# The first expert network sorted by expert into tiles of 128 tokens

### Which function is being tuned?

```python
# L0: 1024 tokens xf, 256 features, E = 8 experts of 176, K = 2 of them per token, shared part of 352
probs = softmax(xf @ gate_w.T)
weights, indices = top_k(probs, 2)
weights = weights / weights.sum(-1, keepdims=True)
combine = einsum('tk,tke->te', weights, one_hot(indices, 8))
h = silu(einsum('td,edh->teh', xf, w_gate)) * einsum('td,edh->teh', xf, w_up)
out = einsum('teh,ehd,te->td', h, w_down, combine)
sh = silu(xf @ shw_gate) * (xf @ shw_up) @ shw_down
out = out + sigmoid(xf @ shgate_w)[:, None] * sh
x = x + out
# the next conditioning: ek = exp(min(k, 30)), ekv = ek * v, both known from the start of the kernel
# forward and backward scans over 256 steps: a = a * decay + ekv_t ; b = b * decay + ek_t
num = nf + nb - ekv + euk * vf
den = df + db - ek + euk
base = sigmoid(r) * num / max(den, 1e-08)
```

### Which lines change?

L0's network takes the form of L3's: the choices are sorted by expert into 23 tiles of 128, each tile is gathered, turned, put through the gate/up and down products of its one expert, and placed in memory; at the end the two rows of each token are read back, scaled by their gates, added and turned back. The expert products are single f32 products. The shared part stays dense, 3 chunks. The next conditioning is broken into 48 VectorE steps, two beside each tile, and into one group of four GpSimd additions and products beside every third tile. Gate table, rank, plan and the first two chunks of weights are loaded during the stage before.

```diff
-    l0_weights = ExitStack()
+    sorted_tiles, l0_weights = ExitStack(), ExitStack()
+    sorted_early = {n: sorted_tiles.enter_context(nc.sbuf_tensor("L0" + n, shape, F32)) for n, shape in
+                    (("wgate", [P, CH, NE + 1]), ("rank", [P, 8, NE]), ("plan", [P, PLAN]), ("wgu", [P, 2, 2 * C]))}
+    sorted_early["loaded"] = sem("sorted_loaded")
...
+                for n, source in (("wgate", "L0_gate"), ("rank", "rank"), ("plan", "plan")):
+                    sp.dma_start(sorted_early[n][:], io[source]).then_inc(sorted_early["loaded"], 16)
+                for ch in range(2):
+                    sp.dma_start(sorted_early["wgu"][:, ch, :], io["L0_w"][ch][:, 0:2 * C]).then_inc(sorted_early["loaded"], 16)
...
-    def stage_moe(l, name):
...
+    def stage_sorted(l, name, early):
+        NCH = L0_CHUNKS
+        ET, JW = 2 * NT // P + NE - 1, 24
+        GU, DN = CH * 2 * EH, 2 * C
+        PER = GU + DN
+        RING = 4
+        EXTRA = {0: (2, 1)}
+        WEIGH, SPLIT_WDN, SPLIT_DN = (1, 3, 6), (2, 3, 5), {8: 0, 12: 1, 16: 2}
...
+            @block.sync
+            def _(sp):
+                def load_expert(e):
+                    sp.dma_start(we[:, e * PER:(e + 1) * PER], io[name + "_we"][e]).then_inc(s["ld_late"], 16)
+                sp.wait_ge(s["gu_low"], 1)
+                sp.dma_start(wgu[:, 0, :], io[name + "_w"][2][:, 0:2 * C]).then_inc(s["ld_gu2"], 16)
+                for e in range(LATE):
+                    load_expert(e)
+                for ch in range(NCH):
+                    sp.dma_start(wdn[:, ch, :], io[name + "_w"][ch][:, 2 * C:3 * C]).then_inc(s["ld_dn0"], 16)
+                sp.wait_ge(s["tok_stored"], 16)
+                for e in range(LATE, NE):
+                    load_expert(e)
+                sp.dma_start(w1[:, :, :], io["l1_w1"]).then_inc(ld_w1, 16)
+                for n in range(RING):
+                    sp.wait_ge(s[f"placed{n}"], 16 * len(range(n, ET, RING)))
+                for q in range(4):
+                    for k in range(2):
+                        first = k * NT + 2 * q * P
+                        sp.dma_start(rows[k][:, 2 * q:2 * q + 2, :],
+                                     chosen_dram[first:first + 2 * P, :].rearrange("(a p) d -> p a d", p=P)) \
+                            .then_inc(s[f"back{q}"], 16)
+            @block.gpsimd
+            def _(pool):
+                def gather(j):
+                    need(pool, s["xt_done"], j - RING + 1)
+                    pool.indirect_dma_start(out=xrows[:, j % RING, :], out_offset=None, in_=tok_dram,
+                                            in_offset=bass.IndirectOffsetOnAxis(ap=tokeni[:, j:j + 1], axis=0),
+                                            bounds_check=NT - 1, oob_is_err=False).then_inc(s[f"gathered{j % RING}"], 16)
+                def place(j):
+                    pool.wait_ge(s["eo_ready"], j + 1)
+                    pool.indirect_dma_start(out=chosen_dram, out_offset=bass.IndirectOffsetOnAxis(ap=sloti[:, j:j + 1], axis=0),
+                                            in_=eo[:, j % RING, :], in_offset=None,
+                                            bounds_check=2 * NT - 1, oob_is_err=False).then_inc(s[f"placed{j % RING}"], 16)
+                pool.memset(h[:, :, EH:C], 0.0).then_inc(s["cleared"], 1)
+                for ch in range(NCH):
+                    pool.wait_ge(s["gu_high"], ch + 1)
+                    pool.tensor_tensor(wgu_lo[:, ch % 2, :], wgu[:, ch % 2, :], wgu_hi[:, ch % 2, :],
+                                       ALU.subtract).then_inc(s["gu_low"], 1)
+                def next_sums(i):
+                    k = i % 2
+                    pool.wait_ge(euk_ready, turn_of(l + 1, i) + 1)
+                    pool.wait_ge(scans_ready, turn_of(l + 1, i) + 1)
+                    pool.tensor_tensor(sums[:, k, :, :], scans[:, k, :, 0, :], scans[:, k, :, 1, :], ALU.add)
+                    pstep.link(pool.tensor_tensor(terms[:, k, 0, :], euk[:, i, :], part(fside, i), ALU.mult))
+                    pool.tensor_tensor(sums[:, k, 0, :], sums[:, k, 0, :], terms[:, k, 0, :], ALU.add)
+                    pool.tensor_tensor(sums[:, k, 1, :], sums[:, k, 1, :], euk[:, i, :], ALU.add).then_inc(sums_ready, 1)
+                pool.wait_ge(s["tok_stored"], 16)
+                pool.wait_ge(s["tokeni_ready"], 1)
+                for j in range(RING):
+                    gather(j)
+                pool.wait_ge(s["sloti_ready"], 1)
+                for n in range(ET):
+                    if n + RING < ET:
+                        gather(n + RING)
+                    if n >= 2:
+                        place(n - 2)
+                    if n % 3 == 1:
+                        next_sums(n // 3)
+                place(ET - 2)
+                place(ET - 1)
+            @block.scalar
+            def _(act):
...
+                def tile_high(j):
+                    act.wait_ge(s["xt_done"], j + 1)
+                    need(act, s["egu_done"], j - 1)
+                    act.activation(xt[:, j % 2, :], ps_x[:, 0:C], ACT.Identity).then_inc(s["xt_ready"], 1)
+                def tile_silu(j):
+                    act.wait_ge(s["egu_done"], j + 1)
+                    need(act, s["ht_done"], j - 1)
+                    act.activation(h[:, j % 2, 0:EH], ps_e[:, 0:EH], ACT.Silu).then_inc(s["esilu_done"], 1)
+                def inner_high(j):
+                    act.wait_ge(s["ht_done"], j + 1)
+                    need(act, s["eo_done"], j - 1)
+                    act.activation(ht[:, j % 2, :], ps_h[:, 0:C], ACT.Identity).then_inc(s["ht_ready"], 1)
+                def tile_out(j):
+                    act.wait_ge(s["eo_done"], j + 1)
+                    need(act, s[f"placed{j % RING}"], 16 * (j // RING))
+                    act.activation(eo[:, j % RING, :], ps_o[:, 0:C], ACT.Identity).then_inc(s["eo_ready"], 1)
...
+                for c in range(CH):
+                    act.wait_ge(uk_ready, turn_of(l + 1, NB * c) + NB)
+                    x = euk[:, NB * c:NB * (c + 1), :]
+                    act.activation(x, x, ACT.Exp).then_inc(euk_ready, NB)
...
+                for n in range(ET + 2):
+                    if n < ET:
+                        tile_silu(n)
+                    if n + 2 < ET:
+                        tile_high(n + 2)
+                    if 1 <= n <= ET:
+                        inner_high(n - 1)
+                    if n in EXTRA:
+                        silu(*EXTRA[n])
+                    if n >= 2:
+                        tile_out(n - 2)
+                    if n in SPLIT_WDN:
+                        dn_split(SPLIT_WDN.index(n))
+                    if n in SPLIT_DN:
+                        inner_split(SPLIT_DN[n])
...
+            @block.vector
+            def _(dve):
...
+                def tile_product(j):
+                    dve.wait_ge(s["esilu_done"], j + 1)
+                    x = h[:, j % 2, 0:EH]
+                    dve.tensor_tensor(x, x, ps_e[:, EH:2 * EH], ALU.mult).then_inc(s["eprod_ready"], 1)
+                def next_piece(op):
+                    if op < 4:
+                        i, step = 0, op + 1
+                    else:
+                        i, step = (op + 2) // 6, (op + 2) % 6 + 1
+                    if i == NP:
+                        step = op % 2 + 5
+                    if step <= 4:
+                        piece_scan(dve, l + 1, i, i % 2, step)
+                    else:
+                        i -= 1
+                        piece_quotient(dve, l + 1, i, i % 2, step - 5)
...
+                product(2, 0)
+                for n in range(ET + 2):
+                    if n < ET:
+                        tile_product(n)
+                    if n < 24:
+                        next_piece(2 * n)
+                        next_piece(2 * n + 1)
+                    if n in EXTRA:
+                        product(*EXTRA[n])
+                    if n in WEIGH:
+                        weigh(WEIGH.index(n))
+                    if n - 4 in SPLIT_WDN:
+                        dn_split(SPLIT_WDN.index(n - 4))
+                    if n - 1 in SPLIT_DN:
+                        inner_split(SPLIT_DN[n - 1])
+                def combine(q):
+                    dve.wait_ge(s["scaled"], q + 1)
+                    for j in (2 * q, 2 * q + 1):
+                        ins = dve.scalar_tensor_tensor(out=rows[0][:, j, :], in0=rows[1][:, j, :], scalar=gates[:, 8 + j:9 + j],
+                                                       in1=rows[0][:, j, :], op0=ALU.mult, op1=ALU.add)
+                    ins.then_inc(s["y_ready"], 1)
+                for n in range(4):
+                    dve.wait_ge(s["down_done"], n + 1)
+                    x = quarter(xT, n)
+                    dstep.mark(dve.tensor_tensor(x, x, ps_y[:, n % 2, n // 2, :], ALU.add))
+                for q in range(4):
+                    combine(q)
+                dstep.wait()
+                for n in range(4):
```

(96 more changed lines are left out.)

551 lines of the change are left out of this document (258 added, 293 removed).

### What does the profiler show before the change?

How to read it: one execution, slowest core, us unless ns; L and a number is a source line. 1 busy time by engine, 2 the same in 40 slices (tenths; PEclk the granted TensorE clock), 3 DMA queues, 4 the chain that set the end, 5 groups by cost and what they waited for, 6 DMA issues and landing times. The chain is left out here.

```text
span 1240.2 us, 17262 instructions
## 1 busy us (share of the span) xinstructions
PE 1157.1 (93%) x5876; PEld 821.5 (66%) x5876; DVE 923.9 (74%) x1870; ACT 650.9 (52%) x1523; POOL 538.6 (43%) x457
## 2 busy tenths in 40 slices
PE   7989999999999999999789998999999997688998
PEld 2445656556557776645468885999999983257677
DVE  8967677676766998895645444799999999976544
ACT  3267776767656454744534442544444445823542
POOL 2057767676541322351055442354555541233561
PEclk9989999999998999999989999999999999789999
DMA  2132212121102101520235443111111102033223
GB/s 103 30 85 61 52 43 68 36 61 35 35 1 61 42 27 38 184 90 1 83 113 161 150 130 79 35 35 35 35 35 35 31 1 88 0 139 120 64 72 105
DMA packets 35366, 80.57 MB, mean 65 GB/s; under 512 B 6458, under 2 KB 18544, under 8 KB 32720
## 3 DMA queue, kind: packets, MB, share of 16 engines
q1 hardware_dynamic: 27920, 68.40, 17.8%
q0 software_dynamic: 5280, 8.98, 3.0%
q10 hardware_dynamic: 2080, 2.10, 0.5%
HBM read 60.92 MB, written 9.31 MB: 57 GB/s over the span
## 5 line engine op out<-in xcount | busy, mean ns | idle before, releaser
L196 POOL TENSOR_TENSOR sums<-scans 128x512 f32<-128x512 f32 x56 | 75.0, 1339 | 288.8 <-DVE scans L179 196.5
L604 POOL TENSOR_TENSOR probs<-probs,stats 128x512 f32<-128x512 f32 x64 | 83.7, 1308 | 105.4 <-DVE stats L776 105.4
L666 ACT ACTIVATE probs<-ps_s,stats 128x256 f32<-128x256 f32 (+1 forms) x256 | 104.4, 426 | 29.0 <-DVE stats L770 28.8
L213 DVE RECIPROCAL sums<-sums 128x256 f32<-128x256 f32 x56 | 97.5, 1740 | 13.5 <-POOL sums L201 13.5
L770 DVE CUSTOM_DVE_ANT_0 ps_s<-ps_s,mask 128x256 f32<-128x256 f32 (+1 forms) x256 | 83.3, 387 | 24.5 <-PE ps_s L902 24.2
L201 POOL TENSOR_TENSOR sums<-sums,terms 128x512 f32<-128x512 f32 x56 | 76.1, 1358 | 4.4
L2704 PE MATMUL K_ps_kvp<-K_wqkv_hi,K_xin_hi 128*128 128x256 f32 x256 | 74.7, 292 | 0.0
L878 PE MATMUL ps_p<-xin,wkvq 128*128 128x512 f32 x144 | 70.0, 609 | 4.3 <-ACT qraw L655 2.3
L673 ACT ACTIVATE probT<-ps_t 128x768 f32<-128x768 f32 x64 | 52.2, 816 | 39.9 <-PE ps_t L913 39.9
L2704 PE MATMUL K_ps_kvp<-K_wqkv_lo,K_xin_hi 128*128 128x256 f32 x256 | 72.3, 282 | 0.0
L2704 PE MATMUL K_ps_kvp<-K_wqkv_hi,K_xin_lo 128*128 128x256 f32 x256 | 72.2, 282 | 0.0
(11 more groups left out here) (502 smaller groups left out, 3392.8 us busy)
## 6 DMA issues: line engine op xcount, KB each, us to landing
E_fc<-l_fc_dram SPq DMA_DIRECT2D x16, 1024.0 KB, 5.9
qswap<-qraw SPq DMA_DIRECT2D x60, 128.0 KB, 2.3
ahead<-l_wqkv_dram SPq DMA_DIRECT2D x16, 384.0 KB, 3.2
L3we<-L_we_dram SPq DMA_DIRECT2D x8, 608.0 KB, 7.3
L0wgu<-L_w_dram SPq DMA_DIRECT2D x14, 256.0 KB, 2.7
wkvq<-w_l0a_dram SPq DMA_DIRECT2D x4, 512.0 KB, 4.1
wo<-w_l0a_dram SPq DMA_DIRECT2D x4, 512.0 KB, 3.6
K_wo<-l_wo_dram SPq DMA_DIRECT2D x16, 128.0 KB, 2.0
```

The costliest lines, as they stand in the source:

```text
L196: pstep.mark(pool.tensor_tensor(sums[:, k, :, :], scans[:, k, :, 0, :], scans[:, k, :, 1, :], ALU.add))
L213: dstep.mark(dve.reciprocal(den, den))
L604: pool.tensor_tensor(p1, p1, rs[:, 0:2].unsqueeze(2).to_broadcast([P, 2, T]), ALU.mult)
L666: ins = act.activation(dst[:, i % 2, :], src[:, i % 2, :], ACT.Exp, bias=stats[:, g % 4, 4 + i:5 + i], scale=-1.0, accum_out=stats[:, g % ...
```

### What were the times without the change?

| | before |
|---|---|
| median of 3 runs | 1240.21 us (1239.3 to 1241.48) |
| profiled execution's time / its span | 1242.02 us / 1240.2 us |
| PE, DVE, ACT, POOL busy over the span | 1157.1, 923.9, 650.9, 538.6 us |
| L0 network: router's first product | 373.2 us |
| L0 network: last of the four adds to x starts, and lasts | 510.6 us, 0.687 us |
| L3 network: router's first products on the chain of waits | 1105.39 us |
| L3 network: last placing of rows (indirect DMA) leaves GpSimd's queue | 1216.57 us |
| L3 network: the reload of placed rows lands, last turn back of rows on TensorE ends | 1228.92 us, 1231.58 us |
| L3 network, chain of waits: one half of a shared gate/up product on PE | 1.38 + 1.36 us |
| L3 network, chain of waits: a gather from issue's end to landing | 3.21 and 4.21 us |

### What was expected?

L0's network was taken as TensorE-bound before, GpSimd setting much of the new loop's pace. Start 404 us, loop some 95 us with sums, reload 12 and adds 3 gave 515 us, plus 4; with lower clock 1246 us, range 1232 to 1262.

### Did it help?

Run time went up by 1.8%.

The median of three runs rose from 1240.21 to 1262.90 us (1262.24 to 1263.51), a ratio of 1.0178 with a 95% interval of 1.0158 to 1.0197: 22.7 us slower. The profiled execution took 1262.9 us (span 1260.6 us), that of before 1242.02 us (span 1240.2 us).

The account below looks back on a forecast made before the run.

Parts of the forecast that it names:

- Slower, through GpSimd's queue: Whole kernel: 1246 us, slower by over 0.2% with chance 0.60, as gathers, placings and sums share GpSimd's in-order queue.
- plus 4 us by the end of the stage: End of L0's network: last add at 515 us, against 511.3 us before.
- The rival: L0's tile loop: sums sink into GpSimd's gaps, loop 72 us, kernel about 1220 us; faster by over 0.2%: chance 0.28.
- The loop's term: L0's tile loop without sums: L3's 78.1 us, less shared gate/up halves of 2.75 us, gives about 67 us.
- The sums' term: GpSimd in L0's tile loop: eight groups of 4.0 us, 32 us in all, 3 to 6 us hidden; loop some 95 us.
- The start: L0's router to first tile: 31 us at full clock from the router's old start at 373 us, about 404 us.
- The first group of sums: First of eight GpSimd groups in L0's tile loop, counted at 4.0 us like the others.
- The tail: After L0's tile loop, ending near 500 us: reload and turning 12 us, adds 3 us, to 515 us.
- The four terms together: L0's network: start about 404 us, loop about 67, sums 32 less 3 to 6 hidden, tail 12 plus 3; 515 us.
- The dense stage as the starting point: L0's network before the change: bound by TensorE, busy 59.47 of 62.00 us at full clock.
- TensorE's clock: L0's tile loop: TensorE, busy only 60%, may be granted a lower clock, adding a little beyond plus 4 us.

### Why was the prediction wrong in size and right in kind?

The main cause of the outcome is that the next conditioning's sums stand in the same in-order GpSimd queue as the tiles' gathers and placings. The queue is full for the whole loop, and so the sums, which had room beside the dense chunks (GpSimd was busy 18.8 of 62 us there), are paid almost in full. With the sums alone left out the kernel took 1229.1 us instead of 1262.9, and with half of them left out 1248.6; the kernel before, with its sums, took 1240.2. With VectorE's scans and reciprocals left out instead, the queue stayed as full (60.7 of 75 us busy against 61.2) and the loop kept 80.0 of its 86.2 us from first to last placing. So the sorted form without the sums is 11 us faster than the dense form with them, and in it the sums cost 34 us.

- **Slower, through GpSimd's queue: right.** The forecast was 1246 us with a range of 1232 to 1262; the time was 1262.9 us, just above it. The forecast of plus 4 us by the end of the stage was 13 us short: it is 17.4 us.
- **The rival, that the sums sink into GpSimd's gaps and the kernel takes 1220 us: did not happen.** Over 64.5 us of the loop GpSimd was busy 54.7 us and most of the rest was its own issue. L3's busy share of 44.47 in 78.1 us promised room that was not there. Its 42 indirect DMAs at 0.3 us of issue each are 13 us more. Most of the rest lay at the ends of its loop: 6.9 us before the first placing, and behind the last gather 0.9 to 3.2 us before each of the last six placings, where GpSimd waits for the tile's rows.
- **The loop's term was the step that failed: the time of a loop without sums, mis-sized by 9 us.** I took L3's 78.1 us, subtracted four halves of shared products (11 us) to get 67 us, and added the sums. The stage with its sums left out took 75.8 us by the same marks, from the second turning of rows (406.3 us) to the start of the reload (482.0 us). What failed is the subtraction: the halves run on TensorE, largely beside GpSimd's queue. GpSimd's first and last placing in L3, of the kernel before, are 64.5 us apart, with the starts of four of its halves in between:

```profile
1152.85 1.02 POOL L1451 DMA_INDIRECT chosen_out_scratch<-L3eo,L3sloti  x1 [6.92 <-DVE L3eo L1604]
...
1217.31 0.98 POOL L1451 DMA_INDIRECT chosen_out_scratch<-L3eo,L3sloti  x1 [3.22 <-DVE L3eo L1604]
```

The 1216.57 us of the table ahead is the queue's own entry for the last one. The sorted L0 stage with its sums left out and no half in between took 59.9 us, 2.7 us a tile, which is what a gather and a placing occupy. Taking 11 us of TensorE work away bought less than 5 us.
- **The sums' term: 3 to 6 us were to hide in gaps and each group was to last 4.0 us.** A group lasted 4.5 us beside VectorE's scans, 36.0 us in all. From the first tile's product to the last placing it was 102.9 us with the sums and 72.4 us without: 30.5 us, against 26 to 29 us forecast. This was near: 5.5 us of the 36.0 did hide, as forecast, and the groups were longer by 4 us in all.
- **The start: 404 us forecast, 407.3 us measured** by the forecast's mark, the second turning of rows; the first tile's product follows at 408.6 us. The forecast gave 31 us from the router's first product, and it took 37.0 us. That it came out only 3 us late was luck: the router started at 370.4 us instead of 373.2. The tiles' first rows are gathered only when the table of tokens is made at 401.4 us; GpSimd waits 11.5 us for it, and TensorE then 3.7 us for the rows. Where I took L3's first stretch at full clock, this one had 0.87 and then 0.72.
- **The first group of sums**, which I had counted like the others, comes before the first placing: it waits until 418.35 us for the first piece's scans, 8.2 us, with the next gathers behind it. The wait as such is not the price: it stands in the kernel without the sums as well, until 416.6 us. With all sums left out the first placing starts at 419.8 instead of 425.3 us, 4.3 us of it counted from the first tile's product, where the group lasts 5.3 us.
- **The tail: 12 + 3 us forecast after the last row has landed.** The reload of the placed rows starts at 513.8 us, 2.3 us after the last placing's start, and the last add ends 14.9 us later. This was right.
- **The four terms together:** the start was 3 us short, the loop without sums 9 us, the sums 3 us (28 in the forecast's sum) and the tail nothing. That is 15 us in all, from the forecast's 514 us, rounded there to 515, to the 528.7 us measured.
- **The dense stage as the starting point.** The forecast called it bound by TensorE, busy 59.47 of 62.00 us. The same row has VectorE busy 60.85 us, and TensorE's waits there, 2.6 us, were for VectorE's products. Both were nearly full; the sum didn't use this.
- **TensorE's clock, which was to add a little (2 us in the sum): it cost the loop nothing, and what it cost behind the stage is not shown to come from the loop.** TensorE was busy 72% of the loop, where the forecast had 60%. With TensorE filled by two unread products beside most tiles the granted clock was 1.00 and the loop as long as before (86.8 against 86.2 us from first to last placing). From the next stage's first product to the end of the span the kernel after takes 730.6 us against 727.7. In that part 23 of the next stage's first products fill 12.8 us at a granted clock of 0.77, where 24 took 10.4 us at 1.00 before. The expert stage after it starts 22.6 us later than before (658.4 against 635.8 us), its approach at 0.64 instead of 0.76. The parts from there to the last network's router give 0.9 us of that back and the network's approach 1.9 us, so that it begins its tiles 19.8 us late (1162.3 against 1142.5 us).

The kernel before and then the kernel after, the next stage's first products (start and end; length; busy us of PE, PEld, VectorE, ScalarE and GpSimd; granted clock; DMA share; GB/s):

```profile
512.50:522.90 10.40, 10.37 (x24) 4.58 (x25) 9.11 (x18) 9.27 (x14) 8.46 (x8) 1.00 0.91 329
```

```profile
530.00:542.80 12.80, 12.80 (x23) 5.53 (x24) 11.92 (x19) 11.23 (x16) 9.83 (x9) 0.77 0.93 338
```

The loop's clock doesn't explain this. The kernel with TensorE filled was at 1.00 in the loop and up to the end of the stage (first line), and still had 0.87 in the next 12.8 us (second line). The kernel without the sums was at 1.00 from its first placing to its last, at 0.96 from there to the end of the stage, and then at 0.78 (third line, of that kernel).

```profile
509.10:525.90 16.80, 12.69 (x54) 8.39 (x52) 11.19 (x23) 7.13 (x14) 0.99 (x1) 1.00 0.39 125
525.90:538.70 12.80, 12.80 (x28) 5.99 (x29) 11.91 (x19) 11.24 (x16) 9.81 (x9) 0.87 0.94 339
```

```profile
497.40:510.20 12.80, 12.80 (x24) 5.63 (x25) 11.92 (x19) 11.23 (x16) 9.79 (x9) 0.78 0.95 341
```

In all five sorted kernels TensorE stands idle for 3.4 to 3.8 us right before these products, and 1.0 us in the kernel before. No run separates that wait from other reasons. From that product to the end of the span the five took 727.5 to 730.7 us.

The Trainium skill's page Perfetto Trace Analysis, section Optimization Strategy, says that the most-contended engine may change over a kernel's stretches and that such stretches may gain from being interleaved. This case's trace agrees with the first half: TensorE is busy 91% of the span of the kernel after, but in the tile loop GpSimd is the full one (54.7 of 64.5 us busy, and most of the rest its issue). The interleaving here put the conditioning's sums beside the one stretch in which their engine was already full.

### What carries over to other kernels?

Before work is laid beside a loop, count for the engine that will carry it what the loop itself puts into that engine's in-order queue, issue gaps included: here a gather and a placing already took 2.7 us of GpSimd for each tile, so nearly every further microsecond there was a microsecond of the kernel (34 us for 36.0 us of sums). When a loop of another stage is taken as a model, find which engine sets its pace first; removing work from another engine shortened this one by far less than that work lasts (11 us of TensorE work, less than 5 us). And an in-order queue that holds both prefetches and other work delays the prefetches by the whole of the other work, which here showed up as TensorE's waits for gathered rows. Whether the sums would have cost less on another engine, or ahead of the loop or behind it, no run tried.

### What did the runs show of the hardware?

GpSimd and VectorE slowed each other. With VectorE's scans and reciprocals left out, the three 256-wide operations of a group of sums took 0.92, 0.78 and 0.72 us on average; beside the scans 1.08, 0.96 and 1.08 us. The scans pay too. In the kernel after and then in the one without the sums, VectorE's first scan of each of the eight pieces (404 to 515 us in the first kernel, 411 to 479 us in the second; count, busy us, mean ns, idle before):

```profile
L177 DVE TENSOR_TENSOR_SCAN scans<-decay,ekv 128x256 f32<-128x256 f32 x8 | 13.7, 1711 | 0.0
```

```profile
L177 DVE TENSOR_TENSOR_SCAN scans<-decay,ekv 128x256 f32<-128x256 f32 x8 | 5.5, 682 | 0.0
```

VectorE's timeline of the kernel after shows one of them:

```profile
431.45 0.34 DVE L1797 TENSOR_TENSOR mod<-mod,L0ps_y 128x176 f32<-128x176 f32 x1 [3.77 <-ACT mod L1698]
431.71 2.30 DVE L177 TENSOR_TENSOR_SCAN scans<-decay,ekv 128x256 f32<-128x256 f32 x1
433.93 1.14 DVE L179 TENSOR_TENSOR_SCAN scans<-ekv,decay 128x255 f32<-128x255 f32 x1
```

The first scan took 2.30 us, and the same operation at 412.02 us, with GpSimd idle, 0.68 us. The Trainium skill's page SBUF — State Buffer, section SBUF: two separate sides, says that VectorE with two SBUF inputs and a GpSimd operation that reads SBUF lock one pair of ports against each other, the one that starts first keeping it for its whole instruction. The trace agrees that the two slow each other. Whether the one that started first kept the ports it can't say: the scan started at 431.71 us, 0.46 us before GpSimd's first sum (432.17 us), and yet ended at 434.01 us, after that sum's end at 433.45 us; but GpSimd's placing had run since 431.13 us and ended only at 432.14 us. No run here shows which of the two held the ports at what time.

A granted clock of 0.84 to 0.87 over the tile loop, a mix of the 1.2 and 2.4 GHz levels, left no mark on the loop's length. A clock of 1.00 in the loop and up to the end of the stage did not keep the next stage's first 12.8 us at the full level: they had 0.87, with TensorE busy throughout and idle for 3.7 us right before.
